# A vision-transformer tower: patch embedding of groups 4 to 7 as fp32r products of high and low parts

## The diff under test

Groups 0 to 3 are embedded as before. ScalarE rounds `wf` to fp32r (`wfs[..., 0, :]`) at the start, and VectorE subtracts to get the low part (`wfs[..., 1, :]`) in pass 1. For groups 4 to 7 ScalarE writes the high part of the pixels, in two halves of three chunks, and VectorE subtracts the low part. A tile is then six products of the high pixels with high and low weights side by side (384 columns) and six of the low pixels with the high weights (192 columns). VectorE adds the second 192 columns and the bias, and then the first 192. A pixel slot for group 7 is released by the low part.

```diff
--- before.py
+++ after.py
@@ -48,6 +48,7 @@
 HID = 768
 HC = HID // P
 XSLOTS = 3
+XS = 4
 XC = C * PIX // P
 OC = OLD // P
 EPS = 1e-5
@@ -125,6 +126,9 @@
         os_ = spare[:, 4 * E:8 * E].rearrange("p (r t e) -> p r t e", r=2, t=TILES)
         gl = sb("gl", [P, HC, GT + P])
         osc = sb("osc", [P, E])
+        wfs = sb("wfs", [P, XC, 2, E], F32R)
+        x_hi = sb("x_hi", [P, XC, GT], F32R)
+        x_lo = sb("x_lo", [P, XC, GT], F32R)
         first_s = sb("first_s", [P, 1])
 
 
@@ -185,6 +189,7 @@
             "pe_fold", "pe_embed", "pe_t1", "pe_qk", "pe_v", "pe_s", "pe_pt", "pe_pv", "pe_ct", "pe_o", "pe_t2",
             "pe_f1", "pe_f2"))
         pe_cls_t = sem("pe_cls_t")
+        act_wf, dve_wf, act_xh, dve_xl = map(sem, ("act_wf", "dve_wf", "act_xh", "dve_xl"))
 
         act_x1, act_qk, act_exp, act_pt, act_ct, act_x2, act_g, act_w = map(sem, (
             "act_x1", "act_qk", "act_exp", "act_pt", "act_ct", "act_x2", "act_g", "act_w"))
@@ -219,7 +224,9 @@
         @block.sync
         def _(sp):
             def load_x(g):
-                if g >= XSLOTS:
+                if g >= XSLOTS + XS:
+                    sp.wait_ge(dve_xl, 2 * (g - XSLOTS - XS + 1))
+                elif g >= XSLOTS:
                     sp.wait_ge(pe_embed, TILES * (g - XSLOTS + 1))
                 sp.dma_start(x_s[:, g % XSLOTS], xt[g]).then_inc(x_in[g % XSLOTS], 16)
 
@@ -312,6 +319,26 @@
                     last = mm(bank[:, 0:E], x_s[:, g % XSLOTS, c, t * P:(t + 1) * P], wf[:, c % 2, c // 2, :],
                               c == 0, c == XC - 1)
                 last.then_inc(pe_embed, 1)
+
+            def embed_split(g, t, bank):
+
+                tok = slice(t * P, (t + 1) * P)
+
+                def both(c):
+                    return mm(bank[:, 0:2 * E], x_hi[:, c, tok], wfs[:, c].rearrange("p r e -> p (r e)"), c == 0,
+                              c == XC - 1)
+
+                if t == 0:
+                    pe.wait_ge(act_xh, 2 * (g - XS + 1))
+                if (g, t) == (XS, 0):
+                    pe.wait_ge(dve_wf, 1)
+                for c in range(XC - 1):
+                    both(c)
+                for c in range(XC):
+                    if t == 0 and c % 3 == 0:
+                        pe.wait_ge(dve_xl, 2 * (g - XS) + c // 3 + 1)
+                    mm(bank[:, 0:E], x_lo[:, c, tok], wfs[:, c, 0, :], False, False)
+                both(XC - 1).then_inc(pe_embed, 1)
 
             def turn(bank, xn, t, at):
 
@@ -460,7 +487,7 @@
                     pe.wait_ge(dve_val, 1)
                 elif a > 3:
                     pe.wait_ge(dve_h2, TILES * (a - 3) + t + 1)
-                embed(a, t, embed_bank(a, t))
+                (embed_split if a >= XS else embed)(a, t, embed_bank(a, t))
 
             def turn_group(p):
                 pe.wait_ge(dve_xn, p + 1)
@@ -760,6 +787,7 @@
                 act.dma_start(x_s[:, g % XSLOTS], xt[g]).then_inc(x_in[g % XSLOTS], 16)
 
             load_x(3)
+            act.activation(wfs[:, :, 0].rearrange("p (c ph) e -> p ph c e", ph=2), wf[:], ACT.Copy).then_inc(act_wf, 1)
             act.wait_ge(dve_init, 2)
             act.wait_ge(win_in, 16 * 3)
             act.activation(win_s[:, 0:2], win_raw, ACT.Copy).then_inc(act_w, 1)
@@ -776,6 +804,14 @@
                 if d >= 1:
                     act.wait_ge(pe_f1, 3 * d)
                 high(xT2, v_ps[1], slice(0, GT)).then_inc(act_x2, 1)
+
+            def x_high(a):
+                act.wait_ge(x_in[a % XSLOTS], 16 * (a // XSLOTS + 1))
+                if a > XS:
+                    act.wait_ge(pe_embed, TILES * a)
+                for half in range(2):
+                    at = slice(3 * half, 3 * half + 3)
+                    act.activation(x_hi[:, at], x_s[:, a % XSLOTS, at], ACT.Copy).then_inc(act_xh, 1)
 
             high_1(0)
             qk_out(0, 1)
@@ -799,6 +835,8 @@
                 if prj:
                     high_1(p)
                 exp(s0)
+                if a >= XS and emb:
+                    x_high(a)
                 p_out(s0)
                 if i in (1, G - 2):
                     qk_out(p, 1)
@@ -950,8 +988,16 @@
                 dve.wait_ge(pe_embed, TILES * a + t + 1)
                 if a >= 2 and t == 0:
                     dve.wait_ge(pool_hb, a - 1)
-                dve.tensor_tensor(h_s[:, a % 2, t, :], embed_bank(a, t)[:, 0:E], pbias_s,
-                                  ALU.add).then_inc(dve_h, 1)
+                if a >= XS:
+                    link(dve.tensor_tensor(h_s[:, a % 2, t, :], embed_bank(a, t)[:, E:2 * E], pbias_s, ALU.add))
+                dve.tensor_tensor(h_s[:, a % 2, t, :], embed_bank(a, t)[:, 0:E],
+                                  h_s[:, a % 2, t, :] if a >= XS else pbias_s, ALU.add).then_inc(dve_h, 1)
+
+            def x_low(a, half):
+                dve.wait_ge(act_xh, 2 * (a - XS) + half + 1)
+                at = slice(3 * half, 3 * half + 3)
+                dve.tensor_tensor(x_lo[:, at], x_s[:, a % XSLOTS, at], x_hi[:, at].bitcast(F32),
+                                  ALU.subtract).then_inc(dve_xl, 1)
 
             def norm_stats_1(a):
                 dve.wait_ge(dve_h, TILES * (a + 1))
@@ -1027,6 +1073,8 @@
                     finished(i - 2, 0)
                 if i >= 2:
                     summed = softmax_sum(s0)
+                if a >= XS and emb:
+                    x_low(a, 0)
                 if 2 <= i < G - 1:
                     finished(i - 2, 1)
                 dve.wait_ge(pool_hb, d + 1)
@@ -1034,6 +1082,8 @@
                     dve.wait_ge(pe_o, TILES * d + t + 1)
                     dve.tensor_tensor(h2[:, d % 2, t, :], d_ps[t][:, 0:E], hb_s[:, d % 4, t, :],
                                       ALU.add).then_inc(dve_h2, 1)
+                if a >= XS and emb:
+                    x_low(a, 1)
                 dve.wait_ge(dve_h2, TILES * (d + 1))
                 stats(lambda t: h2[:, d % 2, t, :], 1, TILES)
                 if i == 1:
@@ -1074,6 +1124,11 @@
                 context(s1, summed)
                 if prj:
                     masks_z(p)
+                if i == 1:
+                    dve.wait_ge(act_wf, 1)
+                    dve.tensor_tensor(wfs[:, :, 1].rearrange("p (c ph) e -> p ph c e", ph=2), wf[:],
+                                      wfs[:, :, 0].rearrange("p (c ph) e -> p ph c e", ph=2).bitcast(F32),
+                                      ALU.subtract).then_inc(dve_wf, 1)
                 if i == G - 1:
                     normalise(lambda t: h2[:, i % 2, 0, :], xn2, 1, 1, ("early", 0), at=2).then_inc(dve_xn2, 1)
 
```

## The program it belongs to

```python
def reference(x, cls_tok, proj_weight, proj_bias, pinv, w_qkv, b_qkv, w_out, b_out, in_weight, in_bias, out_weight):
    # x: 128 images of 3 x 64 x 64; patches of 16 x 16, so 16 tokens an image, E = 192
    w = jnp.einsum('po,eco->ecp', pinv, proj_weight.reshape(192, 3, 1024)).reshape(192, 3, 16, 16)
    xp = x.reshape(128, 3, 4, 16, 4, 16)
    h = (jnp.einsum('bcipjq,ecpq->bije', xp, w) + proj_bias).reshape(128, 16, 192)
    h = jnp.concatenate([broadcast(cls_tok), h], axis=1)                    # 17 tokens
    h = h + attention(layernorm(h), w_qkv, b_qkv, w_out, b_out)              # 12 heads of 16
    h = h + gelu(layernorm(h) @ in_weight.T + in_bias) @ out_weight          # 768 hidden
    return h
```

## The kernel as it stood

| | before |
|---|---|
| time, median of 3 runs | 219.1 us (217.38 to 219.67) |
| the profiled execution | 219.71 us, span 217.9 us |
| granted TensorE clock, mean | 0.992 |
| PE busy | 205.2 us (94%) |
| DVE busy | 124.9 us (57%) |
| ACT busy | 97.5 us (45%) |
| POOL busy | 30.1 us (14%) |
| chain that ended last | PE 81%, DVE 8%, ACT 4%, issue 4% |

### Its profile

How to read it: one execution, slowest core, us unless ns; L and a number is a source line. 1 busy time by engine, 2 the same in 40 slices (tenths; PEclk the granted TensorE clock), 3 DMA queues, 4 the chain that set the end, 5 groups by cost and what they waited for, 6 DMA issues and landing times.

```text
span 217.9 us, 6075 instructions
## 1 busy us (share of the span) xinstructions
PE 205.2 (94%) x2483; PEld 186.4 (86%) x2483; DVE 124.9 (57%) x373; ACT 97.5 (45%) x243; POOL 30.1 (14%) x36
## 2 busy tenths in 40 slices
PE   7999899995879999999999999999999898999995
PEld 3777899974669999899989998999899788879994
DVE  1001775984599466946694669376936756555201
ACT  0202023571338912891289118921893485354240
POOL 9000257110013010301030103010300000111000
PEclk9999999998899999999999999999999999999999
DMA  6997762633421362520220132012200121010011
GB/s 182 347 360 251 252 222 73 182 34 57 71 102 39 33 188 51 74 99 36 51 28 0 39 54 23 3 38 48 27 3 36 39 28 11 3 39 0 2 39 54
DMA packets 35963, 17.54 MB, mean 80 GB/s; under 512 B 28256, under 2 KB 33248, under 8 KB 35936
## 3 DMA queue, kind: packets, MB, share of 16 engines
q1 hardware_dynamic: 34464, 14.77, 26.6%
q10 hardware_dynamic: 1472, 2.38, 3.5%
HBM read 13.88 MB, written 3.27 MB: 79 GB/s over the span
## 4 chain that ended last, share of the span: by engine, by line
PE 81%; DVE 8%; ACT 4%; issue 4%; DMA 1%; POOL 0%; SPq 0%; DVEq 0%; ACTq 0%
PE d L288 33%; PE mid L288 27%; PE a_ps L288 8%; PE v L288 4%; PE a_ps L369 3%; PE a_ps L392 2%; DMA pinv_s<-pinvt 1%; PE v L319 1%; DVE st L855 1%; PE v L320 1%; DVE wt_s L897 1%; ACT cT L666 1%; ACT qZ L673 1%; ACT pT L657 1%; DVE ssum L887 1%
## 5 line engine op out<-in xcount | busy, mean ns | idle before, releaser
L1108 POOL TENSOR_TENSOR rstd<-ve,mhalf 128x2 f32<-128x2 f32 (+1 forms) x18 | 12.4, 691 | 169.3 <-DVE ve L859 169.3
L288 PE MATMUL d<-xT,win_s 128*128 128x256 f32 x210 | 27.1, 283 | 0.8 <-DVE wt_s L976 0.4
L288 PEld LDWEIGHTS d<-xT,win_s 128*128 128x128 f32 x210 | 25.3, 188 | 2.1 <-DVE xT L873 0.6
L288 PE MATMUL d<-wf,x_s 128*128 128x192 f32 x144 | 25.9, 331 | 0.6 <-DVE wf L934 0.6
L288 PEld LDWEIGHTS d<-wf,x_s 128*128 128x128 f32 x144 | 23.1, 190 | 1.5 <-DVE wf L934 1.0
L650 ACT ACTIVATE pexp<-ssub 128x272 f32<-128x272 f32 x16 | 6.9, 428 | 34.1 <-DVE ssub L881 34.0
L878 DVE TENSOR_REDUCE smax<-mid 128x24 f32<-128x408 f32 x16 | 9.3, 580 | 16.7 <-PE mid L288 16.4
L657 ACT ACTIVATE pT<-a_ps 102x512 f32<-102x512 f32 x15 | 9.0, 598 | 20.5 <-PE a_ps L369 20.5
L734 ACT ACTIVATE gl<-d,bin_s 128x256 f32<-128x256 f32 x42 | 16.5, 479 | 2.4 <-PE d L288 2.3
L288 PE MATMUL mid<-w_s,gl 128*128 128x192 f32 x96 | 17.4, 328 | 0.0
L288 PE MATMUL d<-w_s,gl 128*128 128x192 f32 x96 | 17.0, 327 | 0.0
(11 more groups left out here) (128 smaller groups left out, 394.2 us busy)
## 6 DMA issues: line engine op xcount, KB each, us to landing
x_s<-xt SPq DMA_DIRECT2D x6, 768.0 KB, 6.5
wt_s<-wt SPq DMA_DIRECT2D x8, 288.0 KB, 4.6
x_s<-xt ACTq DMA_DIRECT2D x2, 768.0 KB, 5.9
v_dram<-wt_s SPq DMA_DIRECT2D x8, 192.0 KB, 2.0
vbd<-v_dram SPq DMA_DIRECT2D x96, 16.0 KB, 2.0
out_p<-wt_s SPq DMA_DIRECT2D x8, 192.0 KB, 1.9
pinv_s<-pinvt SPq DMA_DIRECT2D x8, 128.0 KB, 5.5
w_s<-w ACTq DMA_DIRECT2D x1, 576.0 KB, 4.1
```

The lines of the kernel that those rows point to most:

```text
L288: return pe.matmul(out, lhsT, rhs, start=start, stop=stop)
L1108: pool.tensor_tensor(rstd[:, ln, at:at + n], ve[:, ln, at:at + n], mhalf[:, 0:n], ALU.pow).then_inc(pool_rstd, 1)
```

## Timing with the edit

The edit saved 1.0% of the run time.

| | before | after |
|---|---|---|
| time, median of 20 runs each | 218.83 us (217.33 to 220.57) | 216.13 us (214.97 to 218.76) |
| ratio after / before | | 0.990, 95% interval 0.9872 to 0.9928 |
| the profiled execution | 219.71 us, span 217.9 us | 218.17 us, span 216.3 us |
| PE busy | 205.2 us | 204.5 us |
| DVE busy | 124.9 us | 134.5 us |

The account below looks back on a forecast made before the run. The prediction took TensorE, busy for 94% of the span, as the bound. From 219.1 us it took 0.8 us gained in four groups and added 0.4 us lost at the start, 218.7 us; it predicted 218.6 us, from 216.6 to 220.2 us.

Parts of the forecast that it names:

- the bound: Whole kernel where the change acts: TensorE limits the time, busy for 94% of the span.
- TensorE's saving: Embedding of groups 4 to 7: 2.14 us a tile becomes about 1.7 us, saving 0.38 us a tile, 3.0 us in all.
- losses: VectorE's chain leaves about 0.8 us of TensorE's 3.0 us gain; the first scores lose about 0.4 us.
- the case in which VectorE hides the subtractions: Groups 4 to 7: VectorE subtracts in its gaps, TensorE keeps 3.0 us, 216.1 us; faster by over 1% had chance 0.20.
- VectorE's chain: Each embedding pass: second softmax and exponential 0.57 us late, token copy only 0.14 to 0.25 us earlier, next transposes wait.
- The start: Before the first scores: high weight copy delays GpSimd, whose 3.86 us ends about 0.8 us later; scores lose about 0.4 us.

## Afterwards

### Why the prediction came near in time and was wrong in its parts

**The main cause.** The kernel went from 218.83 to 216.13 us, ratio 0.990 (0.9872 to 0.9928), because TensorE embeds a tile of groups 4 to 7 in 0.22 to 0.24 us less: from first weight load to the load behind the tile, 2.16 us became 1.92 us for the first tile of a pass and 1.90 us became 1.68 us for the second. In the four passes that embed these groups TensorE's busy time fell by 1.75 us and the time by 1.77 us (87.74 to 85.97 us). With the old products put back and all the preparation left in, the same four passes took 87.74 us again and the kernel 219.14 us, ratio 1.0001. Either tile shows as twelve products in the trace, the old one as twelve fp32 passes, the new one as six wide products (384 columns) and six narrow ones (192 columns). A wide one is spaced 0.162 us, no less than an fp32 pass (1.90 / 12 = 0.158 us); the gain lies in the narrow ones, spaced 0.123 us.

**What was right.** The forecast was 218.6 us, from 216.6 to 220.2 us, with a change of less than 1% as the likeliest case. The measured median, 216.13 us, lies below that range; the measured ratio of 0.990 takes the 219.1 us it started from to 216.9 us, inside it, and is a gain of 1% where 0.2% was forecast. TensorE was indeed the bound, and the products were priced well: 0.17 us for a wide and 0.11 us for a narrow one, where 0.162 and 0.123 us were measured.

**Where it was luck.** The forecast came as near as it did because two errors partly cancel: it took 3.0 us for TensorE's saving, which was 1.8 us, and charged 2.6 us of losses, 2.2 us in the passes and 0.4 us at the start, of which the traces show none. It also named the case in which VectorE hides the subtractions and TensorE keeps the whole 3.0 us, at 216.1 us. Its mechanism is what happened, but that its time is the measured median is luck too: the four passes gave 1.8 us.

**The step that was mis-sized: TensorE's saving.** The forecast set 2.14 us for the old tile against 1.7 us for the new one and saved 0.38 us a tile, 3.0 us in all. The 2.14 us is the record of a whole first tile, to the end that the profile gives its last product; the 1.7 us is twelve spacings without such an end. By records that first tile went from 2.14 to 1.91 us (101.90 to 103.81 us after), from load to load from 2.16 to 1.92 us. Measured alike, either way, the saving is 0.22 to 0.24 us, 1.8 us for eight tiles. The Trainium skill, "Perfetto Trace Analysis", section "Per-engine timelines", says that the end of a TensorE record is estimated and not observed. The trace agrees as far as it can: the record of the old second tile ends at 107.98 us, when the next product has run since 107.82 us.

**The step that fell: VectorE's chain.** The forecast let the extra subtraction and the second PSUM add delay the second softmax by 0.57 us, and with it the exponential, ScalarE's copy of the turned (transposed) tokens and the next transposes, so that of 0.76 us a pass only 0.14 to 0.25 us would be left (its own terms give 0.14 to 0.19 us). In the trace the second softmax maximum of pass 3 starts 10.76 us after the first in both kernels (95.11 to 105.87 us before, 94.78 to 105.54 us after): no delay. Counted from the first maximum, the subtraction made VectorE's statistics 0.75 us late, and not the 0.96 us of a whole half; the first PSUM add was then only 0.34 us late, the context product behind the second add 0.17 us, and the second maximum not at all. The work was hidden by idle time of 0.32 and 0.47 us and by overlap, as VectorE starts an instruction up to 0.09 us before the record of the one ahead ends. The slack of the copy shrank from 0.71 to 0.27 us by 0.44 us, about what TensorE's two shorter tiles took (0.46 us). With 5 to 6 us of VectorE and of ScalarE work put into the four passes under the old products nothing was lost. With the high and low parts of the pixels left out of three passes under the new products, those passes took 21.44 to 21.49 us each, against 21.49 to 21.50 us with them: at most 0.05 us gained. The chain itself is real: with the second half of the low part subtracted twice, the second maximum came 0.87 us later, TensorE's gap ahead of the transposes grew from 0.31 to 0.81 us, and each pass by 0.48 us. The forecast put the change past that edge, and it lies short of it.

**The start.** The high copy of the weights, 1.16 us on ScalarE, did hold GpSimd up, but by 0.42 us (its four subtractions ended at 35.47 and not 35.05 us) where 0.8 us was forecast, for which no row was named: the copy began at 28.98 us, in time that ScalarE had spent waiting for a transfer (until 29.63 us before). The first scores waited 0.36 us for VectorE, against 0.37 us before: no loss where 0.4 us was forecast. VectorE had an idle time of 0.54 us between that point and the scores.

**Why side by side.** With the high and low weights multiplied apart, 18 products of 192 columns a tile, the kernel took 218.37 us, ratio 1.0018, as before the change. A 192-column product costs 0.111 us there and a 384-column one 0.162 us (0.81 us for five), so one wide product takes 0.162 us where two narrow ones take 0.222 us. Six times that is 0.36 us a tile; it comes to 0.26 us, in part because the narrow products behind the wide ones take 0.123 us and not 0.111 us. The Trainium skill, "TensorE: Matmul & The Clock Gate", section "LDWEIGHTS (loading the stationary operand)", has a weight load take as many nanoseconds as it has columns, divided by 1.2, an estimate of 107 ns for 128 columns: by that a 192-column product is bound by its load. The 0.111 us agrees, but no run here varies the load, so a fixed cost of each product beside one by its columns is not excluded.

**What stays open.** The medians differ by 2.7 us, the ratio says 2.2 us (1.6 to 2.8), the passes 1.8 us, and so do the spans of the executions whose mean granted clock was 0.999 or more (216.0 and 214.2 us). The passes are shown; the rest is within the interval. Whether the change also makes TensorE's clock fall less often in the stretch ahead of these passes was not settled: the mean clock reached 0.999 in 18 of 31 executions before and in 15 of 20 after, too few to tell. Nor was the second PSUM add tested alone; only the trace shows that it was hidden.

### What to carry to other kernels

Price a tile of products by the same measure in both kernels, best from its first weight load to the load that follows it; a duration with the last product's end in it, set against a sum of spacings without one, counted 0.38 us here for 0.22 to 0.24 us. Where a narrow product costs nearly what a wide one does, put more moving columns behind the same loaded weights: with 18 narrow products a tile instead of six wide and six narrow ones this split gained nothing. Work on other engines is free until it has eaten the slack of the next wait; add up all idle times along that chain before charging it, and test the edge by doing the work twice.

### What the runs showed of the hardware that was not expected

- An fp32r product with 128 x 128 weights was spaced 0.111 us at 192 columns, 0.118 us at 256 (30 products in 3.54 us, 112.12 to 115.66 us before) and 0.162 us at 384: from 192 to 384, twice the columns cost 1.46 times as much. Behind products of 384 columns those of 192 were spaced 0.123 us.
- VectorE instructions overlap where the later one does not wait for the earlier: the context product started at 105.07 us, while the add ahead of it is recorded from 104.80 us for 0.36 us. The two adds, of which the second waits for the first, do not: 104.42 us and 0.35 us, then 104.80 us.
- The granted clock falls in some executions after a stretch where TensorE waits with gaps for the attention of the first group. In 54 to 59 us it was 0.80 in the profile before and 0.50, the lower level of 1.2 GHz, in the profile after; in the profile with the second half subtracted twice it stayed at 1.00 all through the first 70.91 us, though TensorE's loads stood idle there much as in the others (1.59 and 0.94 us ahead of that place; 2.10 and 0.94 us before, 1.46 and 0.94 us after). What decides is not shown.

That window, before:

```profile
54.00:59.00 5.00, 4.10 (x73) 3.08 (x66) 1.91 (x4) 1.84 (x8) 0.00 (x0) 0.80 0.47 50
```

After:

```profile
54.00:59.00 5.00, 4.25 (x30) 3.45 (x17) 2.00 (x4) 1.95 (x8) 0.00 (x0) 0.50 0.46 52
```

The counts do not compare: the 48 products of the scores start at 54.22 us before and at 53.20 us after, ahead of the window. What the lower level costs shows in the same eight loads of the attention's output product, 1.27 us from 58.13 us before, at 1.00, and 2.04 us from 57.62 us after. Nothing that the change added or moved runs in that window.
